# A decoder layer with two of eight experts: the second residual folded into the expert rows

### Which function is being tuned?

```
x1  = layernorm(x  + linear_attention(x))          # eps 1e-5
x2  = layernorm(x1 + cosine_similarity(x1, ctx))
scores, idx = top_k(softmax(x2 @ gate_w), 2);  scores /= sum(scores)
h   = gelu(x2 @ w1[e] + b1[e])                     # erf form, 8 experts, 128 -> 512
y   = h @ w2[e] + b2[e]                            # 512 -> 128
out = layernorm(x2 + sum over k of scores[k] * y[idx[k]])
```

### What does the change do?

The expert tile's result becomes 2wy + x2, with x2 taken from the row buffer, and the gate weight is stored doubled; the sum of a token's two rows is then 2(x2 + w1y1 + w2y2), and the last norm uses 4 eps. `x2_all` and its copies go. A row buffer is loaded again only when the scaled result has been written (`yw_ok`). In the tail a partition holds 16 neighbouring tokens instead of every 128th; VectorE does every add; the last tile is normalized on VectorE.

```diff
-        out_dram = out.rearrange("(t p) d -> p t d", p=P)
-        y_dram = y_rows[0:TOP * T, :].rearrange("(k t p) d -> p k t d", k=TOP, p=P)
+        out_dram = out.rearrange("(p t) d -> p t d", p=P)
+        y_dram = y_rows[0:TOP * T, :].rearrange("(k p t) d -> p k t d", k=TOP, p=P)
...
-            def keep_x2(m, p, q):
-                sp.wait_ge(x2_ok, 2 * (m + 1))
-                sp.dma_start(x2_all[:, bass.ds(2 * m, 2), :], pay[q][:, :, 0, 0:P]).then_inc(kept[p], 16)
...
             def load_row(j, i, r):
-                at_least(sp, xe_ps, j - RING + 1)
-                at_least(sp, wrow_ok, j - RING + 1)
+                wait_apart(sp, (xe_ps, j - RING + 1))
+                at_least(sp, yw_ok, 2 * (j - RING + 1))
...
-            def add_choices(q):
-                t0, t1 = GROUPS[q]
-                pool.wait_ge(ld_y[q], 16 * TOP)
-                pool.tensor_tensor(z1[:, t0:t1, :], y_in[:, 0, t0:t1, :], y_in[:, 1, t0:t1, :], ALU.add).then_inc(z1_pool, 1)
...
-                pool.tensor_scalar(ve3[:, t0:t1], mv3[:, t0:t1, 1], LN_EPS, None, ALU.add).then_inc(ve3_ok, 1)
+                pool.tensor_scalar(ve3[:, t0:t1], mv3[:, t0:t1, 1], TOP * TOP * LN_EPS, None, ALU.add).then_inc(ve3_ok, 1)
...
-                for t in range(t0, t1):
+                for t in range(t0, min(t1, TILES - 1)):
                     act.activation(o_sb[:, t, :], z[:, t, :], ACT.Identity, bias=nmr3[:, t:t + 1],
                                    scale=rstd3[:, t:t + 1]).then_inc(o_ok, 1)
...
-                dve.tensor_tensor(pay[q][:, :, :, WEIGHT], share[:, :, :],
-                                  rgsum[:, :].rearrange("p (t o) -> p t o", o=1).broadcast_to([P, 2, TOP]),
-                                  ALU.mult).then_inc(w_ok, 1)
+                dve.scalar_tensor_tensor(out=pay[q][:, :, :, WEIGHT], in0=share[:, :, :], scalar=float(TOP),
+                                         in1=rgsum[:, :].rearrange("p (t o) -> p t o", o=1).broadcast_to([P, 2, TOP]),
+                                         op0=ALU.mult, op1=ALU.mult).then_inc(w_ok, 1)
...
-                    dve.tensor_scalar(y_sb[r][:, t, :], ysum[:, t, :], wrow[r][:, t:t + 1], None, ALU.mult).then_inc(yw_ok, 1)
+                    dve.scalar_tensor_tensor(out=y_sb[r][:, t, :], in0=ysum[:, t, :], scalar=wrow[r][:, t:t + 1],
+                                             in1=xrow[r][:, t, 0:P], op0=ALU.mult, op1=ALU.add).then_inc(yw_ok, 1)
...
-                if q in POOL_GROUPS:
-                    dve.wait_ge(z1_pool, POOL_GROUPS.index(q) + 1)
-                else:
-                    dve.wait_ge(ld_y[q], 16 * TOP)
-                    dve.tensor_tensor(z1[:, t0:t1, :], y_in[:, 0, t0:t1, :], y_in[:, 1, t0:t1, :], ALU.add).then_inc(z1_ok, 1)
-                    added += 1
-                    dve.wait_ge(z1_ok, added)
-                dve.tensor_tensor(z[:, t0:t1, :], z1[:, t0:t1, :], x2_all[:, t0:t1, :], ALU.add).then_inc(z_ok, 1)
+                dve.wait_ge(ld_y[q], 16 * TOP)
+                dve.tensor_tensor(z[:, t0:t1, :], y_in[:, 0, t0:t1, :], y_in[:, 1, t0:t1, :], ALU.add).then_inc(z_ok, 1)
...
             shift3(len(GROUPS) - 1)
+            t = TILES - 1
+            dve.tensor_scalar(o_sb[:, t, :], z[:, t, :], mv3[:, t, 0:1], rstd3[:, t:t + 1], ALU.subtract, ALU.mult).then_inc(o_last, 1)
```

More of the change, by code:

```diff
@@ L141, in decoder_layer @@
         st2 = sb("st2", [P, 2, 6])
-        x2_all = sb("x2_all", [P, TILES, P])
         x2T = sb("x2T", [P, 2 * P])
@@ L190, in decoder_layer @@
         y_in = sb("y_in", [P, TOP, TILES, P])
-        z1 = w1_raw[:, 0:TILES * P].rearrange("p (t d) -> p t d", d=P)
-        z = w1_raw[:, TILES * P:2 * TILES * P].rearrange("p (t d) -> p t d", d=P)
+        z = w1_raw[:, 0:TILES * P].rearrange("p (t d) -> p t d", d=P)
         st3 = sb("st3", [P, TILES, 6])
@@ L248, in decoder_layer @@
         sent, returns_ok = sem("sent"), sem("returns_ok")
-        kept = [sem(f"kept{p}") for p in range(2)]
         scattered = [sem(f"scattered{p}") for p in range(3)]
@@ L261, in decoder_layer @@
         ld_y = [sem(f"ld_y{q}") for q in range(len(GROUPS))]
-        POOL_GROUPS = (2, 3)
-        z1_ok, z1_pool, z_ok = sem("z1_ok"), sem("z1_pool"), sem("z_ok")
+        assert GROUPS[-1] == (TILES - 2, TILES)
+        z_ok = sem("z_ok")
+        o_last = sem("o_last")
         zsteps, mv3_ok, ve3_ok, rstd3_ok, nmr3_ok, o_ok, stored = (
@@ L366, in fill @@
                                  padding[:, :, :].rearrange("p (e t) c -> p e t c", t=2)[:, :, t, :]).then_inc(filled[p], 16)
-            sp.sem_inc(kept[0], 16)
-            sp.sem_inc(kept[1], 16)
             load_xT(0, 0)
@@ L387, in step @@
                 fill(n, p, h)
-                if s3:
-                    keep_x2(n - 2, p, p)
             pipeline(sp, step)
@@ L396, in _ @@
                          padding[:, 0:DUMMIES * ET // P, :]).then_inc(spare_ok, 16)
-            keep_x2(PAIRS - 2, 0, 0)
             sp.wait_ge(table_ok, 2)
@@ L411, in _ @@
                 load_row(j, 0, j)
-            keep_x2(PAIRS - 1, 1, 2)
             for j in range(RING, EARLY):
@@ L424, in _ @@
             for q, (t0, t1) in enumerate(GROUPS):
-                sp.wait_ge(o_ok, t1)
+                sp.wait_ge(o_ok, min(t1, TILES - 1))
+                if t1 == TILES:
+                    sp.wait_ge(o_last, 1)
                 sp.dma_start(out_dram[:, t0:t1, :], o_sb[:, t0:t1, :]).then_inc(stored, 16)
@@ L536, in _ @@
             expert_tiles(pool, give_back)
-            def add_choices(q):
-                t0, t1 = GROUPS[q]
-                pool.wait_ge(ld_y[q], 16 * TOP)
-                pool.tensor_tensor(z1[:, t0:t1, :], y_in[:, 0, t0:t1, :], y_in[:, 1, t0:t1, :], ALU.add).then_inc(z1_pool, 1)
             for q, (t0, t1) in enumerate(GROUPS):
-                if q + 1 in POOL_GROUPS:
-                    add_choices(q + 1)
                 pool.wait_ge(mv3_ok, t1)
-                pool.tensor_scalar(ve3[:, t0:t1], mv3[:, t0:t1, 1], LN_EPS, None, ALU.add).then_inc(ve3_ok, 1)
+                pool.tensor_scalar(ve3[:, t0:t1], mv3[:, t0:t1, 1], TOP * TOP * LN_EPS, None, ALU.add).then_inc(ve3_ok, 1)
                 pool.wait_ge(ve3_ok, q + 1)
@@ L880, in v_out, with norm2 @@
                 act.activation(vsq[:, :], MM[0:XH, 0:2 * P], ACT.Square, bias=bv[:, :]).then_inc(vT_ok, 1)
-            def norm2(m, p, i, q):
+            def norm2(m, p, q):
                 k = m + 2 if not isinstance(m, int) or m < PAIRS - 2 else m + 3
@@ L886, in norm2 @@
                 if q < 2:
-                    act.wait_ge(kept[p], 16 * (i + 1))
                     act.wait_ge(sent, m + 1)
@@ L942, in step @@
                 if s3:
-                    norm2(n - 2, p, h - 1, p)
+                    norm2(n - 2, p, p)
                 if s2:
@@ L961, in _ @@
             v_out(L)
-            norm2(L - 1, 0, L // 2, 0)
+            norm2(L - 1, 0, 0)
             x2T_out(L - 1)
             cosine_scale(L)
-            norm2(L, 1, L // 2, 2)
+            norm2(L, 1, 2)
             x2T_out(L)
@@ L1427, in _ @@
             expert_tiles(dve, expert_tile, behind=1)
-            for p in range(2):
-                dve.wait_ge(kept[p], 16 * (PAIRS // 2 + 1))
             def shift3(q):
@@ L1437, in shift3 @@
                                          op0=ALU.mult, op1=ALU.mult).then_inc(nmr3_ok, 1)
-            added = 0
             for q, (t0, t1) in enumerate(GROUPS):
-                if q in POOL_GROUPS:
-                    dve.wait_ge(z1_pool, POOL_GROUPS.index(q) + 1)
-                else:
-                    dve.wait_ge(ld_y[q], 16 * TOP)
-                    dve.tensor_tensor(z1[:, t0:t1, :], y_in[:, 0, t0:t1, :], y_in[:, 1, t0:t1, :], ALU.add).then_inc(z1_ok, 1)
-                    added += 1
-                    dve.wait_ge(z1_ok, added)
-                dve.tensor_tensor(z[:, t0:t1, :], z1[:, t0:t1, :], x2_all[:, t0:t1, :], ALU.add).then_inc(z_ok, 1)
+                dve.wait_ge(ld_y[q], 16 * TOP)
+                dve.tensor_tensor(z[:, t0:t1, :], y_in[:, 0, t0:t1, :], y_in[:, 1, t0:t1, :], ALU.add).then_inc(z_ok, 1)
                 dve.wait_ge(z_ok, q + 1)
```

### Where does the old version spend its time?

How to read it: one execution, slowest core, us unless ns; L and a number is a source line. 1 busy time by engine, 2 the same in 40 slices (tenths; PEclk the granted TensorE clock), 3 DMA queues, 4 the chain that set the end, 5 groups by cost and what they waited for, 6 DMA issues and landing times. The chain is left out here.

```text
span 269.3 us, 5245 instructions
## 1 busy us (share of the span) xinstructions
PE 195.0 (72%) x1237; PEld 144.0 (53%) x1238; DVE 151.2 (56%) x578; ACT 112.1 (42%) x273; POOL 121.8 (45%) x143
## 2 busy tenths in 40 slices
PE   2899999787797959687432469889999999940000
PEld 1276666444454536355222359779979999940000
DVE  0355948888879887985618543334434444321760
ACT  1670244453434334324712135535545555510161
POOL 8404010302818273736355662544555555571670
PEclk9986878999999999999755579999999999995555
DMA  7999963045382819192952321212222222105722
GB/s 181 347 301 251 204 151 57 0 131 89 96 161 68 189 53 203 40 199 59 203 114 64 105 73 40 80 41 81 81 80 70 83 81 81 41 39 152 209 65 61
DMA packets 44547, 31.16 MB, mean 116 GB/s; under 512 B 3360, under 2 KB 40992, under 8 KB 44432
## 3 DMA queue, kind: packets, MB, share of 16 engines
q1 hardware_dynamic: 39424, 23.66, 38.7%
q0 software_dynamic: 2528, 5.22, 5.9%
q10 hardware_dynamic: 2576, 2.06, 2.8%
HBM read 13.10 MB, written 16.78 MB: 111 GB/s over the span
## 5 line engine op out<-in xcount | busy, mean ns | idle before, releaser
L531 POOL DMA_INDIRECT y_rows<-prod,ridx x46 | 44.0, 957 | 39.5 <-DVE ridx L1389 32.1
L980 ACT ACTIVATE g_sb<-ps,b_sb 128x256 f32<-128x256 f32 x92 | 36.0, 474 | 30.9 <-PE ps L782 29.3
L796 PE MATMUL ps<-w_sb,g_sb 128*128 x368 | 45.2, 276 | 0.2 <-issue 0.2
L796 PEld LDWEIGHTS ps<-w_sb,g_sb 128*128 128x128 f32 x368 | 42.9, 192 | 1.1 <-issue 0.7
L486 POOL DMA_INDIRECT x_rows<-pay,rowi x32 | 35.3, 1103 | 16.4 <-issue 14.1
L1399 DVE TENSOR_TENSOR ysum<-ps,b_sb 128x256 f32<-128x256 f32 x23 | 9.8, 424 | 47.5 <-PE ps L796 47.5
L602 PE MATMUL ps<-kv,upto 128*128 128x512 f32 x64 | 35.5, 660 | 0.4 <-DVE kv L1043 0.4
L780 PE MATMUL ps<-xeT,w_hi 128*128 128x256 f16 x92 | 25.7, 279 | 4.7 <-ACT g_sb L980 1.6
L781 PE MATMUL ps<-xeT,w_hi 128*128 128x256 f16 x92 | 25.7, 279 | 0.0
L782 PE MATMUL ps<-xeT,w_lo 128*128 128x256 f16 x92 | 25.7, 279 | 0.0
L1077 DVE TENSOR_TENSOR prod<-qn,ps 128x512 f32<-128x512 f32 x32 | 21.6, 681 | 5.7 <-PE ps L602 4.7
(11 more groups left out here) (154 smaller groups left out, 357.8 us busy)
## 6 DMA issues: line engine op xcount, KB each, us to landing
x_rows<-padding SPq DMA_DIRECT2D x18, 520.0 KB, 7.4
kv<-x_rows SPq DMA_DIRECT2D x23, 130.0 KB, 2.2
w_raw<-w_dram SPq DMA_DIRECT2D x1, 2048.0 KB, 9.6
xT_sb<-xT_dram SPq DMA_DIRECT2D x8, 128.0 KB, 3.4
x_sb<-x_dram SPq DMA_DIRECT2D x8, 128.0 KB, 2.7
x_all<-pay SPq DMA_DIRECT2D x8, 128.0 KB, 2.3
x_rows<-padding SPq DMA_DIRECT2D x1, 910.0 KB, 11.6
ctx_sb<-ctxT_dram ACTq DMA_DIRECT2D x1, 768.0 KB, 6.4
```

What stands on the lines that cost most here:

```text
L531: pool.indirect_dma_start(y_rows, bass.IndirectOffsetOnAxis(ap=ridx[r][:, t:t + 1], axis=0), y_sb[r][:, t, :], None).then_inc(returned[r], 16)
L796: last = pe.matmul(y_bank(j, r)[:, t * P:(t + 1) * P], g, w2_sb[:, bass.ds(e * FF + f * P, P)], start=(f == 0), stop=(f == FC - 1))
L980: act.activation(g_sb[r % 2][:, f * ET:(f + 1) * ET], h_bank(j, r)[f], ACT.Gelu, bias=b1_sb[:, bass.ds(e * FC + f, 1)], scale=1.0 / W1_SCA ...
```

### What were the times without the change?

| What | Value |
| --- | --- |
| Median of three runs | 271.15 us (270.27 to 271.64) |
| Profiled execution, its own time | 271.15 us |
| Its span in the trace | 269.3 us |
| PE busy over the span | 195.0 us (72%) |
| VectorE (DVE) | 151.2 us (56%) |
| ScalarE (ACT) | 112.1 us (42%) |
| GpSimd (POOL) | 121.8 us (45%) |
| PE busy from 200 to 237 us | 36.80 of 37.00 us |
| Granted TensorE clock from 200 to 237 us | 1.00 of full speed |
| Expert rows, median from issue to landing over the whole kernel | 2.2 us |

### Faster or slower?

Slower: a run takes 6.3% more time than it did.

| | before | after |
| --- | --- | --- |
| Median of 12 runs each | 270.68 us (267.24 to 274.01) | 286.76 us (284.59 to 289.96) |
| Ratio of after to before, 95% interval | | 1.063 (1.0585 to 1.0675) |
| Profiled execution, its own time | 271.15 us | 284.59 us |
| Its span | 269.3 us | 282.8 us |

The ratios in this document are of mean times, without the executions that are more than 1.5% above the fastest of their kernel, so 1.063 is a little more than the quotient of the two medians. The profiled execution after is the fastest of its kernel, so the two spans differ by 13.5 us where the medians differ by 16.1.

What follows compares the result with a forecast made beforehand. TensorE was taken to set the time between 176 and 237 us, then a serial tail, with the new wait binding the expert loop. +8.6 - 5.4 = about +3 us gave 274.2 us, range 268.5 to 277.5.

Steps and rivals of the forecast that it cites:

- the mechanism: Expert loop: row load waits for the second scaling, lands at 221.6, some 1.1 us late, and depends on TensorE two steps back.
- the term of 0.54 us a step: Expert loop: the new wait makes two steps about 7.7 us instead of 6.6; about 16 late steps, +8.6 us.
- the forecast 7.7: Expert loop: the time in us that two steps were forecast to take with the new wait, instead of 6.6.
- forecast as 0.1 more: Expert loop: the fused operation adds 0.1 us after the second scaling's end, before the row load is issued.
- the tail, -5.4 us forecast: Tail: five groups' adds about 2.9 us, 1.2 to 1.7 of the wait for GpSimd's sum, about 0.9 more: -5.4 us.
- The saved adds (2.9 us): Tail: one VectorE add fewer per group, 0.69 us for four tiles; five groups' adds counted as about 2.9 us.
- the loads did not get shorter: Tail: longer runs per partition were forecast to shorten the loads by up to 1 us.
- the copies of x2: Dropping the x2 copies was said to free transfers that nothing waits for; no time was given for it.

### Why the direction was right and the size was wrong

**The main cause.** The forecast was 274.2 us, 268.5 to 277.5; the kernel became 6.3% slower (ratio 1.063; medians 286.76 and 270.68 us) because a row buffer may be loaded again only when the expert's scaled result has been written. With this wait alone, put into the kernel before, the time rose by 7.5% and the later expert steps went from 3.40 to 4.62 us; with the whole change but x2 copied out of the buffer, so that the load need not wait, the steps were back at 3.46 us on average and the kernel was 1.3% faster than before (0.3 to 2.2%). Between the transposes of tiles 4 and 22, 63.7 us became 80.0.

**Right: the mechanism.** The prediction followed one load: released after the second scaling, issued about 0.9 us later, landing 2.1 us after that, 1.1 us behind TensorE's need, and paid once for two steps, because the release depends on layer 2 two steps back. The trace shows this loop link by link: second scaling ended at 212.14, load issued at 212.96, transposes at 215.18 after an idle time of 0.64 us, and again at 223.94, two steps on. The idle time is less than the 1.1 us because TensorE itself came later, as told below; in the pairs behind this one it reaches 1.01 us.

The load alone is a quarter of the loop's 8.76 us: 130 KB took 2.2 us from issue to landing. The Trainium skill (DMA: Bandwidth & Descriptors, Anatomy of one DMA) puts the fixed part of a transfer at about 2.0 us, most of it the wait for the last write's receipt, measured on GpSimd's queues; the 2.2 us on SyncE's queue here agree in size, but no run here splits them.

**The step that failed: the term of 0.54 us a step, +8.6 us in all.** It was sized as if TensorE's own work in the loop stayed at 3.31 us, so two steps at 7.7 us. TensorE's part took 4.32 us, from the transposes to the end of layer 2. Two steps took 8.76 us in the pair of 215.18 to 223.94 and 8.89 on average, 1.05 us a step more than before, +14.7 us over the last 14 steps and +16.3 from tile 4 to tile 22. Work that had been hidden came out. Before, TensorE's sequencer read the expert number for the next layer 1 some 1.3 to 1.7 us ahead of the transposes that stand before that layer, while TensorE still worked through layer 2. Once it has to stop at the wait for the rows, that read (0.30 us, with 0.15 us and more of register work) starts only after the rows have landed, and TensorE idles 0.61 us between transposes and layer 1. With the read moved ahead of the wait, two steps took 8.12 us on average, and the kernel was 3.6% instead of 6.3% slower than before. So the read accounts for 0.77 of the 1.2 us by which two steps exceeded the forecast 7.7. The rest is in small pieces: the fused scaling takes 0.61 us for the tile's two halves where the plain one took 0.48, forecast as 0.1 more; transposes that start on an idle TensorE take 0.44 us instead of the 0.22 us that they add in a full queue; and before the change two steps took 6.80 us on average, not the 6.62 of the pair from which the forecast was made (TensorE was taken to work without a gap from 176 us on, but from 178 to 183, for one, it was busy for 4.39 us of 5).

The Trainium skill (Perfetto Trace Analysis, Sequencer Loop) says that the sequencer reads one instruction after another, pushes those of its engine into a queue and runs control instructions itself. The trace fits this order of work: with the wait for the rows in front of it, the read started 0.1 us after the transposes instead of 1.3 us ahead of them.

**Mis-sized too: the tail, -5.4 us forecast, -3.0 measured** (18.6 to 15.6 us from the issue of the loads to the last normalization). Two terms fell short. The saved adds (2.9 us) were counted in full, but VectorE takes up a group's aggregation only behind the root of the group before, which GpSimd computes, so a trip of 2.1 us for a group of four tiles became the pace; with these two steps in the other order groups followed at 1.6 us and the tail shortened by another 1.1 to 1.5 us. And the loads did not get shorter: the first group's sum could start 3.92 us after the issue, 3.23 before, although packets went from 512 B to 1 to 2 KB.

**Right: the copies of x2.** Nothing waited for them. The kernel with the wait alone still makes them, the others do not, and all reach the first transposes at 153.0 to 153.9 us on the same chip.

**Put at nothing: the first five tiles, +2.4 us.** The wait explains 0.9 us: the transposes of tile 4 stood idle 0.86 us for their rows. The other 1.5 us lie ahead of it, between the transposes of tiles 0 and 3, and go with the clock: it was granted at 0.50 (1.2 GHz) until 7.8 us after the start of tile 0's transposes in the kernel before, and until 12.9 us after it in the changed kernel. The wait is not what kept it low: with x2 copied out of the buffer it rose after 12.7 us too, and that kernel took 1.3 us longer for these tiles than the kernel before.

**Open.** Why the clock rose sooner in the one trace of the kernel before was not tried. Nor is it known why the changed kernel came to the transposes of tile 0 at 147.8 us and the kernel before at 150.6; of the four other kernels, those with the old and with the new front all came there at 153.0 to 153.9.

### What carries over to other kernels?

When a buffer is released later, follow the whole loop around the ring, from the release to the use of the next load, and compare it with the steps that lie between: here 4.4 us, from the end of layer 2 (210.83) to the transposes of the rows loaded next (215.18), had to fit into one step of 3.3. If it does not fit, add the work that the waiting engine's sequencer used to do ahead, since it comes out behind the wait; and look for a cheap copy that releases the buffer early, which here cost 0.29 us of an engine with time to spare. A shorter operation in a chain between two engines saves nothing while the round trip between them sets the pace.

### What did the runs show of the hardware that was not expected?

TensorE's read of a register from SBUF took 0.30 us and showed up as idle time of 0.6 us where the sequencer had been stopped by a wait just ahead of it; in the kernel before, whose steps do not wait, the same read left no idle time.

In the kernel before with only the new wait put in, one row load took 3.20 us instead of 2.2; TensorE stood idle for 1.72 us, and then its granted clock was 0.50 (1.2 GHz) from 204 to 207 us, with layer 1 at 2.53 us instead of 1.32. In the changed kernel, with idle times of up to 1.01 us between 188 and 252 us, it stayed at 1.00.

Result loads of 2 MB with packets of 1 to 2 KB instead of 512 B moved at 390 GB/s late in the load, but at 231 GB/s in an early stretch (after; window, its length, busy time of PE, PEld, DVE, ACT, POOL, granted clock, share of the DMA engines, GB/s):

```profile
263.00:265.00 2.00, 0.00 (x0) 0.00 (x0) 0.00 (x0) 0.00 (x0) 0.00 (x0) 0.50 0.94 231
265.00:267.00 2.00, 0.00 (x0) 0.00 (x0) 1.60 (x8) 0.00 (x0) 0.32 (x2) 0.50 0.98 327
267.00:269.00 2.00, 0.00 (x0) 0.00 (x0) 1.97 (x11) 0.45 (x2) 1.40 (x2) 0.50 1.06 390
```

Before, with 512 B, the stretches at the same distance from the issue (from 246.98 us) moved 317, 301 and 304 GB/s. So the whole load took about as long, some 8 us, and the first group, on which the tail begins, came later. Why the early stretch is slow was not tried.
